# Third stage joined to the second, inverse transforms of a pair on quarters of the array, two stores a pair

## The chip, the cores and the metric

The kernel runs on the eight cores of one Trainium2 chip. Each core works on its half of one image's tiles, with no exchange between cores. The metric is the device time in microseconds (us) of the slowest core. The five engines are named as in the profile: PE is TensorE (PEld its weight loads), DVE is VectorE, ACT is ScalarE, POOL is GpSimd, SP is SyncE, which here only issues transfers.

## The reference

Two layers, each a group norm (32 groups of 6 channels), a 192x192 channel mix and a per-channel filter in the 8x8 patch frequency domain, added to the input:

```python
def conv(x, w_proj, fft_filter):                 # L0_conv_ref and L1_conv_ref
    y = jnp.einsum('oc,bchw->bohw', w_proj, x)
    yp = y.reshape(b, c, H // 8, 8, W // 8, 8).transpose(0, 1, 2, 4, 3, 5)
    f = jnp.fft.rfft2(yp) * fft_filter
    return jnp.fft.irfft2(f, s=(8, 8))           # back to b, c, H, W
x = x + conv(_gn(x), L0_w_proj, L0_fft_filter)   # x: (4, 192, 256, 256) float32
x = x + conv(_gn(x), L1_w_proj, L1_fft_filter)
```

Everything but the two norms is linear, and is the same for each patch: at each of the 34 real frequencies (64 slots, cosines and sines) the two layers are one 192x192 matrix. The kernel makes those matrices and applies them.

## The kernel before, in words

Three stages, each a block of its own (`with nc.Block()`), with a wait of all engines for one another between two of them.

**Stage 1** (to some 345 us) reads the whole image as `x_gram`, transforms it into the patch frequencies and sums the products of channels at each frequency (`moments`, in `region`). From these come the means and variances of both norms.

**Stage 2** (to some 450 us on the quickest cores) makes the matrices, for 17 groups of two frequencies. Its *quad loop* (L821 to L835) multiplies the first layer's weights with the moments of group g: `quadA` (L825, L827), and `quadB`, which is two float32 matmuls with 64 columns of weights, each to its own half of the partitions (L831), and one with the weights `wqb` (L832). DVE multiplies the results with `foldA` and `foldB` and sums them (L925); two groups may be in flight (`quad_taken`). Then the variance of the second norm gives R1, DVE makes `rhs`, and the *both loop* (L844 to L873) multiplies the two layers' matrices: L855 full, L857 with 64 rows, L859 with 64 columns, L861 with 64 of each, two matmuls in each line. ACT and DVE round the results to a float16 half and its remainder (L803, L804, L977, L979), times `wscale`. That scale needs an upper bound, which DVE makes from row maxima that PE turns (L866) and spreads (L873) inside the both loop. At the end PE issues the first four pieces of stage 3.

**Stage 3** applies the matrices to the core's four tiles of 128 patch pairs. For a tile:
- 24 *pieces* (L676: four f32 matmuls 128x128 each) transform the input `xin`; ACT rounds a piece to its high half (L1088 or, for a piece of both channel halves, two of L1093), DVE makes the low half (L1183). Four pieces may be in flight (`psF`, PSUM banks 4 to 7).
- *mix* (L1142, 320 f16 matmuls in 32 units): the product with the matrices, copied out to `mixed` by DVE and ACT by turns (L1213, L1117), through banks 0 to 3.
- 24 *quads*: four transposes of `mixed` (L1157, `turn`), an ACT copy to `tring` (L1114), one f32 matmul 128x512 with `inv_sb`, the inverse transform (L1164, `invert`), and a DVE product to `staged` (L1222). After two quads SP stores 512 KB.

`steps` sets the order for all engines: piece p of tile t, then quad p - LAG of tile t - 1 (LAG is 3), with the inverse of the quad before it; then the mix of tile t. So tile 0 has pieces and the mix alone, and behind the last mix stand 24 quads without pieces. A queue is in order on each engine, and only semaphores join them. SP's queue holds loads of `xin` and stores in the same order.

Of the kernel before, what the change touches and what calls it, by code (L numbers as in the profile page):

```python
# [73 lines left out]
TWINS = ((0, 4), (4, 8), (8, 12), (12, GROUPS_K))  # L74

# [7 lines left out]
LAG = 3  # L83
XIN = 3
STAGED = 5
TRING = 3
# [13 lines left out]
def build(nc, x_gram, x_patch, weights, filters, filter_rows, fwd, inv, ident, gmats, out):  # L100
    ctx = ExitStack()
    with ctx:
# [8 lines left out]
        inv_sb = sb("inv_sb", [P, P])  # L111
# [19 lines left out]
        def pair(i):  # L131
# [36 lines left out]
        max_made, max_turned, max_diag, max_ready, bound_made = (  # L168
            sem(n) for n in ("max_made", "max_turned", "max_diag", "max_ready", "bound_made"))
# [9 lines left out]
        t_ready, t_taken, inv_ready, o_done = sem("t_ready"), sem("t_taken"), sem("inv_ready"), sem("o_done")  # L179
# [97 lines left out]
        with nc.Block() as block:  # L277
# [9 lines left out]
            def _(act):  # L287
# [44 lines left out]
                for t in range(TILES):  # L332
# [8 lines left out]
                    if t == 0:  # L341
                        for dst, src in ((wts[:], weights),
                                         (filt[:].rearrange("p l h w -> p l (h w)"), filters), (inv_sb[:], inv), (gm[:], gmats)):
                            act.dma_start(dst, src).then_inc(const_in, 16)
                    act.wait_ge(dc_ready, t + 1)
# [119 lines left out]
            def _(dve):  # L465
# [24 lines left out]
                def filters_by_frequency(part):  # L490
                    flat = filt[:].rearrange("p l h w -> p l (h w)")
                    if part == 0:
                        dve.wait_ge(const_in, 16 * 4)
# [173 lines left out]

        def forward(pe, t, p):

            n, (u, h) = t * PIECES + p, divmod(p, 3)  # L670
# [12 lines left out]
        wqb = sb("wqb", [P, CA], to=mem2)  # L683
# [6 lines left out]
        wscale = sb("wscale", [P, 2], to=mem2)  # L690
        w0r = sb("w0r", [P, 2, CH], to=mem2)
# [37 lines left out]
        ps_max, ps_maxbc = psm[0:8, 256:384], psm[:, 400:408]  # L729
# [4 lines left out]
        with nc.Block() as block:  # L734
# [46 lines left out]
            def _(act):  # L781
# [15 lines left out]
                act.activation(ROOT, VE, ACT.Sqrt).then_inc(root1_done, 1)  # L797

# [13 lines left out]
            def _(pe):  # L812
# [8 lines left out]
                for g in range(GROUPS_K):  # L821
# [8 lines left out]
                    for i in range(2):  # L830
                        pe.matmul(dst[CB * i:CB * i + CB, :], wpt[:, 0, CA:CH], a_row(2 * g + i), start=True, stop=False)  # L831
                    pe.matmul(dst[:, CA:CH], wqb[:], CBk[:, g, CA:CH], start=False, stop=True).then_inc(quad_ready, 1)  # L832
                    if g == 1:
                        pe.wait_ge(means2_made, 1)
                        matvec(pe, ps_wm, wpt[:, 0, :], wpt[:, 2, :], means2[:, 0, :], means2[:, 1, :]).then_inc(carried_ready, 1)  # L835
                    if g == 4:
                        pe.wait_ge(mean1_made, 1)
                        group_mean(pe, ps_gm1, MEAN1).then_inc(mean1_grouped, 1)

                pe.wait_ge(var1_made, 1)  # L840
                group_mean(pe, ps_gv1, VAR).then_inc(var1_grouped, 1)

                pe.wait_ge(fold_made, GROUPS_K)  # L844
                for g in range(GROUPS_K):
# [17 lines left out]
                    if g == 0:  # L863

                        pe.wait_ge(max_made, 1)
                        pe.transpose(ps_max, maxes[:], ident_sb[:, 0:P]).then_inc(max_turned, 1)  # L866
# [5 lines left out]
                        pe.wait_ge(max_diag, 1)  # L872
                        pe.matmul(ps_maxbc, ones[0:8, :], diag8[:], start=True, stop=True).then_inc(max_ready, 1)  # L873
# [7 lines left out]
            def _(dve):  # L881
# [8 lines left out]
                def reciprocal_root(r, root_done, eps_made, grouped):  # L890
                    link(dve, dve.tensor_scalar(VE, grouped, EPS, None, ALU.add))
                    dve.sem_inc(eps_made, 1)
                    dve.wait_ge(root_done, 1)
# [14 lines left out]
                for i in range(2):  # L908
                    rows = cols = slice(CB * i, CB * i + CB)
                    ins = dve.tensor_scalar(wqb[rows, cols], w0t[rows, 1, CA:CH], R0[rows, 1:2], None, ALU.mult)  # L910
# [7 lines left out]
                dve.tensor_tensor(R0INV, VE, R0, ALU.mult)  # L918
# [7 lines left out]

                for g in range(GROUPS_K):
# [9 lines left out]
                    for i in range(2):  # L937
# [4 lines left out]
                            acc[:, 1, g:g + 1]).then_inc(quad_taken, 1)  # L942
                    if g == 3:
# [22 lines left out]
                reciprocal_root(R1, root1_done, var1_eps, ps_gv1)  # L966
# [20 lines left out]
                dve.tensor_reduce(maxes[:, 4:5], R1, AX.X, ALU.max)  # L987
                dve.tensor_reduce(maxes[:, 5:6], R0INV, AX.X, ALU.max).then_inc(max_made, 1)
                make_rhs(0)
                make_rhs(1)  # L990
                dve.wait_ge(max_turned, 1)
                link(dve, dve.tensor_reduce(max8[:], ps_max, AX.X, ALU.max))
                dve.tensor_scalar(diag8[:], ident_sb[0:8, 0:8], max8[:], None, ALU.mult).then_inc(max_diag, 1)
                make_rhs(2)
                dve.wait_ge(max_ready, 1)
                link(dve, dve.tensor_copy(bound[:, 0:8], ps_maxbc))
                w0g0, w1r1, gain1, inv_r0, top = (bound[:, j:j + 1] for j in (0, 2, 3, 5, 6))
                link(dve, dve.tensor_tensor(w0g0, w0g0, bound[:, 1:2], ALU.mult))
                link(dve, dve.scalar_tensor_tensor(out=w1r1, in0=w1r1, scalar=bound[:, 4:5], in1=gain1, op0=ALU.mult, op1=ALU.mult))
                link(dve, dve.scalar_tensor_tensor(out=top, in0=w0g0, scalar=float(CH), in1=inv_r0, op0=ALU.mult, op1=ALU.add))  # L1000
                link(dve, dve.tensor_tensor(inv_r0, inv_r0, w0g0, ALU.add))
                link(dve, dve.scalar_tensor_tensor(out=top, in0=top, scalar=w1r1, in1=inv_r0, op0=ALU.mult, op1=ALU.add))
                link(dve, dve.tensor_scalar(top, top, TINY, 1.0 / MAT_BOUND, ALU.max, ALU.mult))
# [309 lines left out]
```

## Time and profile before

| | us |
|---|---|
| three runs: median, lowest, highest | 811.63, 811.44, 884.26 |
| the profiled execution's own time | 815.38 |
| its slowest core (core 3), first to last instruction | 813.6 |
| its quickest core (core 2) | 785.4 |
| core 3: PE, DVE, ACT, POOL busy | 760.6, 548.3, 433.6, 148.5 |

### The profile page before, as it was taken

What the parts mean: (1) busy time and instruction counts of PE and PEld (TensorE: products, weight loads), DVE (VectorE), ACT (ScalarE), POOL (GpSimd) and SP (SyncE); (2) the same over time, 40 slices, a digit from 0 to 9 for tenths busy, and PEclk for the clock granted to TensorE, in tenths of its full rate; (3) what the DMA queues carried; (4) which work ended last, traced back from release to release, by engine and by line L of the source; (5) the groups of instructions that cost most, each with busy time, mean ns of one, the idle gap of its engine ahead of it and who ended that gap; (6) DMA issues with size and microseconds to landing.
All of it is one profiled execution on the core that took longest, in us unless ns stands there. A gap on an engine that the chain in (4) does not pass through costs nothing. (4 is left out here: it accounts for less than half of the span.)

```text
span 813.6 us, 17124 instructions; the slowest of 8 cores (785.4 to 813.6 us)
## 1 busy us (share of the span) xinstructions
PE 760.6 (93%) x6813; PEld 664.1 (82%) x6813; DVE 548.3 (67%) x1333; ACT 433.6 (53%) x905; POOL 148.5 (18%) x150
## 2 busy tenths in 40 slices
PE   4989989999999999789969988999999999999997
PEld 4889989999999999766645567987798779877964
DVE  3978878788878888956445758357735773577344
ACT  4867597667575816081002458267626762676243
POOL 2305050505050515652013500000000000000000
PEclk9999999999999999955557999999999999999999
DMA  8997356455473100087001347027612761263025
GB/s 256 330 312 211 137 144 194 128 185 174 139 201 112 53 2 1 2 249 159 1 0 24 88 133 233 2 84 266 212 61 91 259 222 51 97 254 145 12 108 203
DMA packets 36062, 112.63 MB, mean 138 GB/s; under 512 B 3216, under 2 KB 13200, under 8 KB 35856
## 3 DMA queue, kind: packets, MB, share of 16 engines
q1 hardware_dynamic: 35120, 109.92, 42.4%
q10 hardware_dynamic: 864, 1.62, 0.7%
q8 instruction: 55, 0.90, 0.5%
q14 instruction: 23, 0.19, 0.1%
HBM read 83.02 MB, written 25.17 MB: 133 GB/s over the span
## 5 line engine op out<-in xcount | busy, mean ns | idle before, releaser
L392 PE MATMUL ps<-fwd_scale,xring 128*128 128x128 f32 x1344 | 155.2, 278 | 3.5 <-DVE high_low L526 3.5
L392 PEld LDWEIGHTS ps<-fwd_scale,xring 128*128 128x128 f32 x1344 | 153.0, 194 | 4.0 <-issue 4.0
L312 ACT ACTIVATE high_low<-ps 128x504 f16<-128x504 f32 x192 | 108.7, 590 | 79.6 <-PE ps L460 44.7
L526 DVE SCALAR_TENSOR_TENSOR high_low<-high_low,ps 128x504 f16<-128x504 f16 x192 | 128.0, 669 | 0.0
L1183 DVE SCALAR_TENSOR_TENSOR high_low<-ps,small,high_low 64x504 f16<-64x504 f32 (+1 forms) x128 | 93.9, 740 | 49.5 <-ACT high_low L1093 35.2
L676 PEld LDWEIGHTS ps<-fwd_sb,xin 128*128 128x128 f32 x768 | 97.2, 194 | 33.2 <-issue 32.8
L363 POOL TENSOR_SCALAR region<-high_low 128x504 f16<-128x504 f16 x64 | 92.1, 1468 | 131.8 <-ACT high_low L312 131.8
L1142 PEld LDWEIGHTS ps<-region,high_low 128*128 128x128 f16 x1280 | 107.0, 99 | 5.2 <-DVE high_low L1183 3.3
L452 PE MATMUL ps<-high_low 128*128 128x192 f16 x512 | 107.5, 248 | 3.9 <-DVE high_low L526 2.9
L1142 PE MATMUL ps<-region,high_low 128*128 128x192 f16 x1280 | 107.8, 248 | 3.1 <-DVE high_low L1183 3.1
L454 PE MATMUL ps<-high_low 128*128 128x192 f16 x512 | 107.4, 248 | 0.0
L676 PE MATMUL ps<-fwd_sb,xin 128*128 128x128 f32 x768 | 99.2, 279 | 4.7 <-DVE high_low L1183 4.6
L1164 PE MATMUL ps<-wts,inv_sb 128*128 128x512 f32 x192 | 98.9, 600 | 3.2 <-ACT wts L1114 2.5
L625 DVE SCALAR_TENSOR_TENSOR region<-ps,tscale,region 128x512 f32<-128x512 f32 x119 | 87.5, 748 | 19.3 <-PE ps L460 19.3
L453 PE MATMUL ps<-region,high_low 128*128 128x64 f16 x512 | 99.1, 194 | 0.0
L300 ACT ACTIVATE junk<-xring 128x1024 f16<-128x1024 f32 x84 | 87.8, 1046 | 1.2 <-DMA xring<-x_gram 1.1
L1222 DVE TENSOR_SCALAR staged<-ps,small 128x512 f32<-128x512 f32 x96 | 71.5, 747 | 20.3 <-PE ps L1164 19.7
L1213 DVE COPY mixed<-ps 128x384 f32<-128x384 f32 x64 | 34.8, 544 | 60.8 <-PE ps L1142 60.8
L1117 ACT COPY mixed<-ps 128x384 f32<-128x384 f32 x64 | 30.6, 478 | 79.8 <-PE ps L1142 79.8
L1114 ACT COPY wts<-ps 128x512 f32<-128x512 f32 x96 | 55.9, 587 | 24.5 <-PE ps L1157 24.0
L1157 PEld LDWEIGHTS ps<-ident_sb,mixed 128*128 128x128 f32 x384 | 52.4, 189 | 15.7 <-issue 13.2
L1157 PE MATMUL ps<-ident_sb,mixed 128*128 128x128 f32 x384 | 58.0, 274 | 0.6 <-issue 0.6
(214 smaller groups left out, 1048.0 us busy)
## 6 DMA issues: line engine op xcount, KB each, us to landing
xring<-x_gram SPq DMA_DIRECT2D x96, 512.0 KB, 6.4
xin<-x_patch SPq DMA_DIRECT2D x32, 768.0 KB, 5.9
out<-staged SPq DMA_DIRECT2D x48, 512.0 KB, 3.0
high_low<-filter_rows SPq DMA_DIRECT2D x1, 3840.0 KB, 26.1
region<-WBp SPq DMA_DIRECT2D x12, 192.0 KB, 3.5
high_low<-filter_rows SPq DMA_DIRECT2D x2, 960.0 KB, 23.3
wts<-weights ACTq DMA_DIRECT2D x1, 1024.0 KB, 10.7
region<-WBp SPq DMA_DIRECT2D x4, 240.0 KB, 4.1
```

The source lines that it names most:

```text
L312: act.activation(high[:, 1:, first:first + CHB], psD[b % 4].rearrange("p (q a s) -> p s (q a)", a=2, s=SLOTS)[:, 1:, :], ACT.Copy, scale=1 ...
L363: pool.tensor_scalar(half_b[:, 1:, cols], high[:, 1:, CA + CHB * b:CA + CHB * (b + 1)], 0.5, None, ALU.mult).then_inc(half_ready, 1)
L392: mm = pe.matmul(psD[b % 4][:, P * q:P * (q + 1)], xring[:, i % XRING, 4 * (b % 2) + q, :], fwd_scale[:, t % 2, :] if t else fwd_chunk[:, ...
L452: pe.matmul(dst, high[:, s, 0:CA], high[:, s, :], start=(s == slots[0]), stop=False)
L453: pe.matmul(dst[:, CA:CH], low[:, s, 0:CA], half_b[:, s, :], start=False, stop=False)
L454: pe.matmul(dst, high[:, s, 0:CA], low[:, s, :], start=False, stop=(s == slots[-1]))
L526: dve.scalar_tensor_tensor(out=low[:, 1:, cols], in0=high[:, 1:, cols], scalar=-1.0 if b < B_BANKS else -2.0, in1=v[:, 1:, :], op0=ALU.mul ...
L676: mm = pe.matmul(psF[n % 4][:, q * P:(q + 1) * P], xin[:, part % XIN, q, CA * h:CA * h + CA], fwd_sb[:], start=True, stop=True)
L1142: mm = pe.matmul(psM[i % 4][:, CH * j:CH * j + CH], xs[:, s, :], wt, start=(n == 0), stop=(n == len(todo) - 1))
L1157: mm = pe.transpose(psT[:, m % 2, TILE * j:TILE * (j + 1)], flat[:, QUAD * c + j::CH // 2], ident_sb[:, 0:P])
L1164: pe.matmul(psO[:, m % 2, :], inv_sb[:], tring[:, m % TRING, :], start=True, stop=True).then_inc(inv_ready, 1)
L1183: return dve.scalar_tensor_tensor(out=o, in0=v, scalar=r, in1=h, op0=ALU.mult, op1=ALU.subtract)
```

## The change

- **Quad loop.** `quadB` is three matmuls with 128 columns of weights instead of two with 64 and one with 128: `wqb` gets three layers, the first two padded with the weights of the other half's place left at zero.
- **The bound of the second stage.** The row maxima are turned and spread inside the quad loop (behind groups 1 and 5, DVE's part behind groups 2 and 8), no longer inside the both loop. In place of the greatest R1 the kernel takes the lowest group variance: PE sums the groups (`ps_groups`, four small matmuls) behind the variance, DVE takes the minimum, ACT its root.
- **Join.** Stage 3 is in stage 2's block, so no engine waits for all others ahead of it. The mix's banks are 4 to 7, shared with the pieces.
- **Pieces.** Order in a part is 2, 0, 1, so that a tile ends on a piece of one channel half; the high half's semaphore counts both half instructions.
- **Quads.** The transposes of two quads (a pair) stand ahead of the inverse of the pair before: ACT copies the even quad, DVE the odd. The inverse of a pair is four f32 matmuls of 64 rows and 64 columns, 512 wide, on the four quarters of the array, to two banks; ACT finishes one bank, DVE the other; each half is stored by itself (256 KB, rows of 2 KB). LAG is 2; the last inverse of a tile stands behind the second unit of the next mix.

```diff
-LAG = 3
+LAG = 2
+LATE_INVERSE = 1
-TRING = 3
+TRING = 4
...
+        def piece_of(p):
+            return p // 3, (2, 0, 1)[p % 3]
...
                     for i in range(2):
-                        pe.matmul(dst[CB * i:CB * i + CB, :], wpt[:, 0, CA:CH], a_row(2 * g + i), start=True, stop=False)
-                    pe.matmul(dst[:, CA:CH], wqb[:], CBk[:, g, CA:CH], start=False, stop=True).then_inc(quad_ready, 1)
+                        pe.matmul(dst, wqb[:, i, :], a_row(2 * g + i), start=(i == 0), stop=False)
+                    pe.matmul(dst[:, CA:CH], wqb[:, 2, :], CBk[:, g, CA:CH], start=False, stop=True).then_inc(quad_ready, 1)
...
                 group_mean(pe, ps_gv1, VAR).then_inc(var1_grouped, 1)
+                for cols, first, dst in ((0, 0, ps_groups[:, 0:22]), (2, 4, ps_groups[:, 22:GROUPS])):
+                    for r in range(2):
+                        mm = pe.matmul(dst, VAR[:, r:r + 1].to_broadcast([P, P]), gm[:, cols + r, first:P:CPG][:, 0:dst.shape[-1]],
+                                       start=(r == 0), stop=(r == 1))
+                mm.then_inc(groups_ready, 1)
...
-        with nc.Block() as block:
             @block.sync
...
-        psM = [ps[:, i, 0:UNIT * CH] for i in range(4)]
+            psM = [ps[:, 4 + i, 0:UNIT * CH] for i in range(4)]
...
+            def stage(t):
+                if t == 0:
+                    for p in range(PIECES):
+                        yield "piece", p
+                    return
+                for p in range(LAG if t < OWN else 0):
+                    yield "piece", p
+                for q in range(QUADS):
+                    yield "turn", (t - 1) * QUADS + q
+                    if q + LAG < PIECES and t < OWN:
+                        yield "piece", q + LAG
+                    if q % 2 and q >= 3:
+                        yield "invert", (t - 1) * PAIRS_Q + q // 2 - 1
+                if t == OWN:
+                    yield "invert", t * PAIRS_Q - 1
...
+                def store(n):
+                    by_half = out[n // CHUNKS, n % CHUNKS].rearrange("(a p) (h q) n -> a h p (q n)", a=2, h=2)
+                    for a, done in enumerate((o_even, o_odd)):
+                        sp.wait_ge(done, n + 1)
+                        sp.dma_start(by_half[a], staged[:, n % STAGED, a]).then_inc(
+                            o_out[n % STAGED], 16)
...
-                def invert(m):
-                    pe.wait_ge(t_taken, m + 1)
-                    if m >= 2:
-                        pe.wait_ge(o_done, m - 1)
-                    pe.matmul(psO[:, m % 2, :], inv_sb[:], tring[:, m % TRING, :], start=True, stop=True).then_inc(inv_ready, 1)
+                def invert(n):
+                    pe.wait_ge(t_even_taken, n + 1)
+                    pe.wait_ge(t_odd_taken, n + 1)
+                    if n:
+                        pe.wait_ge(o_even, n)
+                        pe.wait_ge(o_odd, n)
+                    for h in range(2):
+                        for a in range(2):
+                            rows, cols = slice(SLOTS * a, SLOTS * (a + 1)), slice(SLOTS * h, SLOTS * (h + 1))
+                            mm = pe.matmul(psO[cols, a, :], inv_sb[rows], tring[rows, (2 * n + h) % TRING, :], start=True, stop=True)
+                    mm.then_inc(inv_ready, 1)
+
+                def piece(t, p):
+                    if t and p < 4:
+                        pe.wait_ge((mix_even, mix_odd)[p % 2], UNITS // 2 * t - 1 + p // 2)
+                    forward(pe, t, p)
```

On PE, the first group of the quad loop, before:

```order
L825 MATMUL ps<-region,wpt 128x384
L827 MATMUL ps<-region,wpt 128x64 x2
L831 MATMUL ps<-region,wpt 64x192 x2
L832 MATMUL ps<-region,wqb 128x64
L825 MATMUL ps<-region,wpt 128x384
```

and after:

```order
L843 MATMUL ps<-region,wpt 128x384
L845 MATMUL ps<-region,wpt 128x64 x2
L849 MATMUL ps<-region,wqb 128x192 x2
L850 MATMUL ps<-region,wqb 128x64
L843 MATMUL ps<-region,wpt 128x384
```

The two matmuls of 64 columns have become two of 128; their number is the same.

On PE, from the end of stage 2 to the first quads of tile 1, before (L676 are pieces, L1142 the mix, L1157 transposes, L1164 the inverse):

```order
L861 MATMUL ps<-rhs,foldB 64x192 x2
L676 MATMUL ps<-fwd_sb,xin 128x128 x16
L734 UNCONDITIONAL_BRANCH
L1119 UNCONDITIONAL_BRANCH
L676 MATMUL ps<-fwd_sb,xin 128x128 x80
L1142 MATMUL ps<-region,high_low 128x192 x320
L676 MATMUL ps<-fwd_sb,xin 128x128 x16
L1157 MATMUL ps<-ident_sb,mixed 128x128 x4
L676 MATMUL ps<-fwd_sb,xin 128x128 x4
L1157 MATMUL ps<-ident_sb,mixed 128x128 x4
L1164 MATMUL ps<-wts,inv_sb 128x512
L676 MATMUL ps<-fwd_sb,xin 128x128 x4
```

and after, from the mix on (L689 pieces, L1227 transposes, L1240 the inverse of a pair):

```order
L1212 MATMUL ps<-region,high_low 128x192 x320
L689 MATMUL ps<-fwd_sb,xin 128x128 x8
L1227 MATMUL ps<-ident_sb,mixed 128x128 x4
L689 MATMUL ps<-fwd_sb,xin 128x128 x4
L1227 MATMUL ps<-ident_sb,mixed 128x128 x4
L689 MATMUL ps<-fwd_sb,xin 128x128 x4
L1227 MATMUL ps<-ident_sb,mixed 128x128 x4
L689 MATMUL ps<-fwd_sb,xin 128x128 x4
L1227 MATMUL ps<-ident_sb,mixed 128x128 x4
L689 MATMUL ps<-fwd_sb,xin 128x128 x4
L1240 MATMUL ps<-wts,inv_sb 64x512 x4
L1227 MATMUL ps<-ident_sb,mixed 128x128 x4
```

Two pieces instead of four stand between the mix and the first transposes, and one set of four small inverse matmuls replaces two large ones in every two quads.

## Rows read from the trace of the kernel before

**Rows 1.** Spans and mean granted clock of two cores, profiled execution.
```profile
core 0: 786.5 us, clock 0.971
core 3: 813.6 us, clock 0.935
```
**Rows 2.** Windows, core 0 then core 3: PE, PEld, DVE, ACT, POOL busy, PEclk, DMA, GB/s.
```profile
380.00:390.00 10.00, 10.00 (x66) 6.81 (x65) 9.18 (x55) 0.00 (x0) 0.00 (x0) 1.00 0.01 2
...
380.00:390.00 10.00, 10.00 (x36) 6.63 (x35) 6.84 (x40) 0.00 (x0) 0.00 (x0) 0.50 0.02 5
```
**Rows 3.** PE in the quad loop, core 3, then core 0: start, us, instruction.
```profile
383.73 1.59 PE L825 MATMUL ps<-region,wpt 128*128 128x384 f32 x2
...
386.00 0.91 PE L831 MATMUL ps<-region,wpt 128*64 128x192 f32 x4
386.84 0.69 PE L832 MATMUL ps<-region,wqb 128*128 128x64 f32 x2
387.32 1.59 PE L825 MATMUL ps<-region,wpt 128*128 128x384 f32 x2
...
382.75 0.86 PE L825 MATMUL ps<-region,wpt 128*128 128x384 f32 x2
...
383.94 0.55 PE L831 MATMUL ps<-region,wpt 128*64 128x192 f32 x4
384.41 0.43 PE L832 MATMUL ps<-region,wqb 128*128 128x64 f32 x2
384.68 0.86 PE L825 MATMUL ps<-region,wpt 128*128 128x384 f32 x2
```
**Rows 4.** DVE behind the last product of the quad loop, core 0, then core 3.
```profile
395.69 0.26 DVE L962 TENSOR_REDUCE small<-acc 128x2 f32<-128x102 f32 x1
...
417.45 0.26 DVE L962 TENSOR_REDUCE small<-acc 128x2 f32<-128x102 f32 x1
```
**Rows 5.** PE in the both loop, core 0, at clock 1.00.
```profile
413.84 0.92 PE L855 MATMUL ps<-rhs,foldA 128*128 128x192 f32 x4
414.69 0.59 PE L857 MATMUL ps<-rhs,foldB 64*128 64x192 f32 x4
...
415.69 0.54 PE L861 MATMUL ps<-rhs,foldB 64*64 64x192 f32 x4
416.16 0.92 PE L855 MATMUL ps<-rhs,foldA 128*128 128x192 f32 x4
```
**Rows 6.** PE's first pieces behind the both loop, core 0, then core 3.
```profile
447.45 3.84 PE L676 MATMUL ps<-fwd_sb,xin 128*128 128x128 f32 x32
...
473.29 3.84 PE L676 MATMUL ps<-fwd_sb,xin 128*128 128x128 f32 x32
```
**Rows 7.** DVE from stage 2 to the first pieces, core 0.
```profile
449.03 0.41 DVE L979 SCALAR_TENSOR_TENSOR WBp<-ps,wscale,WBp 128x192 f16<-128x192 f32 x1
454.43 1.47 DVE L1183 SCALAR_TENSOR_TENSOR high_low<-ps,small,high_low 128x504 f16<-128x504 f32 x2 [5.00 <-ACT high_low L1088]
```
**Rows 8.** Chain that ended last, core 3, tile 2: start, us, what.
```profile
588.43 26.40 PE ps L1142 x320
...
622.94 0.86 PE ps L1164 x2
...
625.13 0.86 PE ps L1164 x2
...
669.34 26.40 PE ps L1142 x320
```
**Rows 9.** PE in the last tile's quads, core 0.
```profile
752.43 0.60 PE L1157 MATMUL ps<-ident_sb,mixed 128*128 128x128 f32 x4
...
753.73 0.60 PE L1157 MATMUL ps<-ident_sb,mixed 128*128 128x128 f32 x4
```
**Rows 10.** DVE in stage 3, page's groups: xcount | busy us, mean ns | idle before.
```profile
L1183 DVE SCALAR_TENSOR_TENSOR high_low<-ps,small,high_low 64x504 f16<-64x504 f32 (+1 forms) x128 | 93.9, 740 | 49.5 <-ACT high_low L1093 35.2
...
L1222 DVE TENSOR_SCALAR staged<-ps,small 128x512 f32<-128x512 f32 x96 | 71.5, 747 | 20.3 <-PE ps L1164 19.7
```

More of the change, by code:

```diff
@@ L925, in product @@
                     return dve.tensor_tensor_reduce(out, now, fold, factor, 0.0, ALU.mult, ALU.add, accum_out=total)
+                w0g0, w1g1, inv_r0, top = (bound[:, j:j + 1] for j in (0, 2, 5, 6))
                 for g in range(GROUPS_K):
@@ L1030, in build @@
-        centA = sb("centA", [P, TILE])
-        centB = sb("centB", [P, HALF])
-        psM = [ps[:, i, 0:UNIT * CH] for i in range(4)]
-        psT, psO = ps[:, 0:2, :], ps[:, 2:4, :]
-        def steps():
-            for t in range(OWN + 1):
-                for p in range(PIECES + LAG):
-                    if p < PIECES and t < OWN:
-                        yield "piece", t, p
-                    if p >= LAG and t:
-                        yield "quad", t, p - LAG
-                yield "tile", t, 0
@@ new lines, in finish @@
+                def finish(n):
+                    act.wait_ge(inv_ready, n + 1)
+                    if n >= STAGED:
+                        act.wait_ge(o_out[n % STAGED], 32 * (n // STAGED))
+                    act.activation(staged[:, n % STAGED, 0, :], psO[:, 0, :], ACT.Copy, scale=FIN[:, 1:2]).then_inc(o_even, 1)
+                for t in range(OWN + 1):
+                    for kind, i in stage(t):
+                        if kind == "piece":
+                            take(t, i)
+                        elif kind == "turn":
+                            turn_taken(i)
+                        else:
+                            finish(i)
+                    if t < OWN:
+                        take_dc(t)
+                        for kind, i in mixing(t):
+                            if kind == "invert":
+                                finish(i)
+                            elif i % 2:
+                                act.wait_ge(mix_ready, UNITS * t + i + 1)
+                                act.copy(*unit_views(i)).then_inc(mix_odd, 1)
@@ L1166, in _ @@
[L1166 to L1178 removed]
+                    mm.then_inc((t_even_ready, t_odd_ready)[m % 2], 1)
@@ new lines, in _ @@
+                for t in range(OWN + 1):
+                    for kind, i in stage(t):
+                        if kind == "piece":
+                            take(t, i)
+                        elif kind == "turn":
+                            turn_taken(i)
+                        else:
+                            finish(i)
+                    if t < OWN:
+                        for kind, i in mixing(t):
+                            if kind == "invert":
+                                finish(i)
+                            elif i % 2 == 0:
+                                if i == 2:
+                                    take_dc(t)
+                                leave_unit(t, i)
```

296 lines of the change are left out of this document (159 added, 137 removed).

## The prediction

> **What bounds the kernel now.** I read the cores first, since the metric is the slowest of eight. In the profiled execution core 0 takes 786.5 us and core 3 takes 813.6, at mean clocks of 0.971 and 0.935 [rows 1]. So 27 us of the time are a matter of one core's clock, not of the work. The windows say where: from 380 to 390 us PE is busy for all 10 us on both cores, but core 0 is granted 1.00 (2.4 GHz) and core 3 0.50 (1.2 GHz), and core 3 gets 36 matmul records done where core 0 does 66 [rows 2]. This is the quad loop. Its timeline has the price: a group takes 387.32 - 383.73 = 3.59 us on core 3 and 384.68 - 382.75 = 1.93 on core 0 [rows 3]. The loop's last product is summed at 417.45 on core 3 and at 395.69 on core 0, 21.8 us apart, and the first pieces stand at 473.29 and 447.45, 25.8 apart [rows 4, 6].
>
> In stage 3 both cores run at 1.00, and the chain of waits is nearly all PE. From one mix to the next it is 669.34 - 588.43 = 80.9 us, of which 26.4 are the mix; a step of transposes, piece and inverse takes 625.13 - 622.94 = 2.19, so 24 of them are 52.6 and 1.9 are waits at the tile's ends [rows 8]. Without a piece the step is 753.73 - 752.43 = 1.30 [rows 9], so a piece costs 0.89; the inverse is 0.86, and four transposes are the remaining 0.44. DVE is the next engine: 93.9 us of low halves over 96 pieces is 0.98 a piece, and a product to `staged` takes 0.75 [rows 10], so it works 1.73 us in a step of 2.19. PE bounds.
>
> **The inverse of a pair.** Before, two matmuls: 1.72 us. Now four, on quarters of the array. If all four stream side by side, they need what one needs, 0.86. The trace shows two at a time: L861, two matmuls of 64 rows, 64 columns and 192 wide, takes 416.16 - 415.69 = 0.47 us, where L855, two full ones of the same width, takes 414.69 - 413.84 = 0.85 [rows 5]. One matmul of this width streams 0.86 x 192 / 512 = 0.32, so the set costs 0.15 more than its streaming. Going back to full width, L832 takes 0.27 for 64 columns [rows 3], so I allow 0.27 for the edges. That makes 0.86 + 0.15 + 0.27 = 1.28 us a pair; the bounds are 1.01 (no edges) and, with two at a time, 2 x 0.86 + 0.42 = 2.14. I take 1.28, since L861 shows full overlap as far as it goes. Saved: 0.44 a pair, 12 pairs a tile, 5.3 us.
>
> The four copies and finishes are shared by ACT and DVE now, and could take PE's place. DVE has in a pair 2 x 0.98, a copy (0.75, as the product of that size) and one product, 0.75: 3.46 us. PE has 2 x (0.44 + 0.89) + 1.28 = 3.94. So DVE fits, with 0.5 to spare. `psO` is no longer double: the next set waits for both finishes, but one pair of steps stands between, 2.66 us, against some 0.2 of wait, 0.75 of product and up to 0.75 of what stands ahead of it on DVE. It hides. If it doesn't, the pair goes back towards 4.39.
>
> Waits at a tile's ends: of 1.9 us I take 1.0 off, since the last piece is now of one channel half (one low half instead of two, 0.74 less) and the transposes, the last pair's inverse of the set before and two quads of transposes cover it; 0 and 1.9 are the bounds. The late inverse is one of the 12. A tile with pieces: 5.3 + 1.0 = 6.3 us less, three times: **-18.9**.
>
> **Last tile.** 12 pairs at 2.60 before. Now 0.88 + 1.28 = 2.16 of PE work, but the next set waits for the finish of the last: 1.01 of streaming, 0.2, 0.75 and 0.2 again is also 2.16. I take 2.20, so **-4.8**; the ends are 0 and -7 (1.01 for a set). The tail behind it (a product, a store of half the size) I leave as it was.
>
> **The join.** On core 0 DVE ends stage 2's last rounding at 449.03 + 0.41 and begins its first low half at 454.43: 5.0 us of wait [rows 7], and the four pieces had long been issued (447.45 + 3.84) [rows 6]. Without the block's end ACT goes on to the first piece at once. From there DVE sets the pace of tile 0's 24 pieces, so what it gains at the start reaches the mix. I take 4.8 of the 5.0, and 0.7 for the shorter last piece: **-5.5** (-2 to -6).
>
> **The quad loop.** The number of matmuls stays; two of 64 columns become two of 128 in each group. At clock 1.00 the pair took 0.47 us for 0.32 of streaming and switched shape twice; the new two stream 0.64 without a switch. That is 0.17 more in the row and some 0.25 less at the edges: nothing, 17 times. At 0.50 the pair took 386.84 - 386.00 = 0.84, the new two 1.28: up to 0.35 more a group with what the edges give back, +6 us in all. What counts is the clock. The shape of the work is the only thing in the loop that the change alters, and the evidence is this: core 0 got 1.00 back in the middle of this loop and core 3 did not, with the same instructions; both have it in stage 3, where pieces are full width. So the loop stands at the edge of what brings the clock back, and full-width weights move it to the side of the pieces. I take it that every core has the clock back as early as core 0 or a little earlier: 21.8 less 1 us for a later start of the loop, plus 1.2 for the earlier return: **-22**. Of the further 4.0 us between the two cores up to the first pieces [rows 4, 6] I take **-3**: the both loop begins cold everywhere, and how long differs by core.
>
> The Trainium skill ("TensorE: Matmul & The Clock Gate", Part 1) says that the gate follows how busy PE has been recently. By that rule, with PE busy 10.00 of 10 us, core 3 would have had 1.00 long before; the trace disagrees [rows 2], and this is why I look to the shape.
>
> **The bound's new place.** PE loses two small matmuls and their waits in the both loop (-0.7), DVE's chain of eight small steps goes from between the first groups, where PE had work anyway, and PE gets four small matmuls behind the variance, with a reduction and a step on DVE, all on the path to `rhs`: some 1.2 us. **+0.5** (-1 to +2).
>
> **Sum.** -18.9 - 4.8 - 5.5 - 22 - 3 + 0.5 = -53.7 us. On the profiled execution that gives 815.4 - 53.7 = 761.7; the median of the runs is 3.8 us lower, and gives 811.6 - 53.7 = **758 us**. With the bounds of the single terms the forecast's own range is 746 to 770. A measurement of this kernel tells about 2% from no change, which is 16 us.
>
> **Rivals.**
> 1. *The clock stays at 0.50 in the quad loop on some core.* For it: PE never idles there now and still isn't granted more, and only some cores recover; the width may have nothing to do with it. Against it: everything full width in the trace has the clock. Then -22 and -3 go and +6 comes: 758 + 31 = 789. By the skill's rule above the width would not matter either, and the time would be this one.
> 2. *The four inverses stream only two at a time.* The trace never shows four. Then 2.14 a pair instead of 1.28, 48 pairs: +41, 799 us, within 2% of before.
> 3. *DVE or the stores hold stage 3.* DVE has 3.46 of 3.94 us, and rows of 2 KB replace rows of 4 KB while loads run too. A pair at 4.39 as before, 36 pairs: +16, 774.
> 4. *Slower: the four inverses run one after another.* Place: `invert`, between two sets of transposes. Price: 4 x 0.86 + 0.42 = 3.86 a pair, +124, 882 us. It turns slower than before once a set costs 1.28 + 53.7 / 48 = 2.4 us. L861 speaks against it [rows 5].
> 5. *The clock falls in the last tile.* Transposes are then 0.88 of 2.2 us, against 0.44 of 1.30 before, where it stayed. The last tile's 26 us would double at most: some +20, 778. The skill's page ("TensorE: Matmul & The Clock Gate", Part 4) says that transposes do not count as PE-busy in the same way, and that would bring this about.
>
> **How the numbers follow.** Forecast 0.66; rival 1 0.11, rival 2 0.10, rival 3 0.07, rival 4 0.04, rival 5 0.02. Faster by over 2% is all but rivals 2 and 4, 0.86, less 0.01 for mixtures: 0.85. Within 2%: rival 2 and that, 0.11. Slower: rival 4, 0.04. The range takes in the forecast and rivals 1, 3 and 5, which hold 0.86, with the forecast's own low end: 746 to 790.
>
> **What would show it.** In the profile after: all cores within some 3 us of each other and the quad loop at 1.00 from about 360 us; a group of it at some 1.9 us; no wait of 5 us ahead of the first low half; mix to mix 74.6 us; a set of four inverses near 1.3 us from start to the next transposes, its records starting together; 2.2 us a pair in the last tile. A core still at 0.50 up to 415 us, a set of over 2 us, or PE waiting for DVE in every pair would each prove its step wrong.

## The result, and the profile after

| | us |
|---|---|
| before: median, lowest, highest of 4 runs | 811.54, 809.80, 884.26 |
| after: median, lowest, highest of 4 runs | 1064.94, 1053.48, 1076.92 |
| ratio, 95% interval | 1.300, 1.293 to 1.306 |

The change makes the kernel 30% slower. The forecast was 758 us in a range of 746 to 790. It missed in sign and by 307 us.

In two of the four runs, the profiled one among them, cores 4 and 5 had a lower clock in stage 1 and ended some 20 to 30 us behind the others, as happens in some runs of any of these kernels, and the ratio and the comparisons below leave such runs out. In them the changed kernel counts with 1053.48 and 1053.85 us. The page of the profile is that of its slowest core, core 4 (1075.1 us), and its rows on the whole span show first where the time is. The windows and timelines of this section are those of core 3 (1043.2 us). These are the DMA's busy share in 40 slices, in tenths of the 16 engines, then GB/s, then the chain of waits by engine and line:

```profile
DMA  9974527267200380146032221322212221111111
GB/s 281 326 217 119 162 95 212 70 192 208 69 2 2 90 220 1 39 112 210 7 116 77 103 104 52 123 83 103 95 62 103 103 78 52 52 52 51 51 51 48
...
DMA out<-staged 14%; DMA xin<-x_patch 11%; PE ps L1212 7%; SPq L1107 5%; PE ps L689 5%; DVE high_low L1268 2%; PE ps L1240 2%; PE ps L1227 2%; DVE junk L956 1%; PE ps L885 1%; PE ps L887 1%; PE ps L889 1%; PE ps L891 1%; PE ps L843 1%; PE ps L849 1%
```

Transfers head the chain, and yet the DMA row shows 1 to 3 tenths from the first stores on, and in the last tile 1 tenth and a flat 51 GB/s. At the start of stage 1 the same rows show 9 tenths and 281 to 326 GB/s. Everybody waits for transfers while most of the engines' time is idle, so I looked for a cause that keeps the stores on few engines. A window in the last tile gives the number:

```profile
core 3: us, PE busy (x) PEld busy (x) DVE busy (x) ACT busy (x) POOL busy (x), PEclk, DMA share, GB/s
...
920.00:1040.00 120.00, 23.41 (x96) 10.20 (x96) 8.90 (x14) 7.65 (x13) 0.00 (x0) 0.50 0.13 51
```

0.13 of 16 engines is the time of two. They move 51 GB/s, some 25.6 each. Who waits for them is in the timeline of the same stretch:

```profile
930.00 0.69 ACT L1174 ACTIVATE staged<-ps,small 128x512 f32<-128x512 f32 x1 [9.53 <-DMA out<-staged]
930.01 0.75 DVE L1316 TENSOR_SCALAR staged<-ps,small 128x512 f32<-128x512 f32 x1 [9.35 <-DMA out<-staged]
...
940.24 0.69 ACT L1174 ACTIVATE staged<-ps,small 128x512 f32<-128x512 f32 x1 [9.09 <-DMA out<-staged]
```

A pair takes 940.24 - 930.00 = 10.24 us. PE works for 3.9 of them at the clock of 0.50 that the window shows, and for 2.1 at full clock (run 3). The 10.24 us are the pair's 512 KB at 51.2 GB/s. The loads suffer with the stores, as they would if each has a share on every engine, the two busy ones too. In the page's groups (busy, mean ns | idle before, releaser) the pieces wait 119 us for `xin`, and a load takes 15.2 us to land (before: 5.9):

```profile
L689 PE MATMUL ps<-fwd_sb,xin 128*128 128x128 f32 x768 | 115.4, 305 | 119.8 <-DMA xin<-x_patch 119.4
...
L1316 DVE TENSOR_SCALAR staged<-ps,small 128x512 f32<-128x512 f32 x48 | 35.9, 748 | 109.1 <-DMA out<-staged 105.3
...
xin<-x_patch SPq DMA_DIRECT2D x32, 768.0 KB, 15.2
```

What runs 1, 2 and 4 then show to be the cause stands in one line of the diff: the store's pattern `"(a p) (h q) n -> a h p (q n)"` has an outermost size of 2, where the store before had the 128 rows outermost. The Trainium skill ("DMA: Bandwidth & Descriptors", section "Why a DMA increments its semaphore by 16 and not by 1") states that a transfer is spread over the largest number up to 16 that divides the slowest dimension, if it isn't of size 1, of both patterns, and under "Rules for kernel authors" to put a multiple of 16 outermost. The trace agrees: 2 and a share of 0.13.

Two other parts of the change did what was forecast, in the same profile. The quad loop on core 3 ran at full clock, a group in 383.96 - 381.99 = 1.97 us (core 3 before: 3.59, [rows 3]). DVE went from stage 2's last rounding straight to the first low halves (core 0 before: 5.0 us of wait, [rows 7]):

```profile
381.99 0.86 PE L843 MATMUL ps<-region,wpt 128*128 128x384 f32 x2
382.69 0.56 PE L845 MATMUL ps<-region,wpt 128*128 128x64 f32 x4
383.08 0.87 PE L849 MATMUL ps<-region,wqb 128*128 128x192 f32 x4
383.79 0.33 PE L850 MATMUL ps<-region,wqb 128*128 128x64 f32 x2
383.96 0.86 PE L843 MATMUL ps<-region,wpt 128*128 128x384 f32 x2
...
445.90 0.41 DVE L1028 SCALAR_TENSOR_TENSOR WBp<-ps,wscale,WBp 128x192 f16<-128x192 f32 x1
446.38 9.02 DVE L1268 SCALAR_TENSOR_TENSOR high_low<-ps,small,high_low 64x504 f16<-64x504 f32 x12
```

### The profile page after: what moved, and what is told of

Its sections match the earlier page's. It is cut to its first block, busy times and chain, and to the rows that moved or that the text cites. A ratio compares the mean times of both kernels' runs of the same rounds, so it can differ in the third digit from the quotient of the medians.

```text
span 1075.1 us, 17608 instructions; the slowest of 8 cores (1043.2 to 1075.1 us)
## 1 busy us (share of the span) xinstructions
PE 783.4 (73%) x7013; PEld 684.8 (64%) x7013; DVE 549.1 (51%) x1338; ACT 440.6 (41%) x906; POOL 150.0 (14%) x150
## 4 chain that ended last, share of the span: by engine, by line
DMA 25%; PE 21%; SPq 6%; DVE 5%; ACT 2%; issue 1%; POOL 0%; ACTq 0%; DVEq 0%
DMA out<-staged 14%; DMA xin<-x_patch 11%; PE ps L1212 7%; SPq L1107 5%; PE ps L689 5%; DVE high_low L1268 2%; PE ps L1240 2%; PE ps L1227 2%; DVE junk L956 1%; PE ps L885 1%; PE ps L887 1%; PE ps L889 1%; PE ps L891 1%; PE ps L843 1%; PE ps L849 1%
## 5 line engine op out<-in xcount | busy, mean ns | idle before, releaser
L689 PE MATMUL ps<-fwd_sb,xin 128*128 128x128 f32 x768 | 115.4, 305 | 119.8 <-DMA xin<-x_patch 119.4
L689 PEld LDWEIGHTS ps<-fwd_sb,xin 128*128 128x128 f32 x768 | 106.8, 218 | 122.9 <-DMA xin<-x_patch 121.7
L1268 DVE SCALAR_TENSOR_TENSOR high_low<-ps,small,high_low 128x504 f16<-128x504 f32 (+1 forms) x128 | 94.7, 742 | 171.8 <-ACT high_low L1150 147.9
L401 PE MATMUL ps<-fwd_scale,xring 128*128 128x128 f32 x1344 | 167.5, 291 | 1.2 <-DVE high_low L535 1.2
L401 PEld LDWEIGHTS ps<-fwd_scale,xring 128*128 128x128 f32 x1344 | 165.3, 207 | 1.5 <-issue 1.5
L461 PE MATMUL ps<-high_low 128*128 128x192 f16 x512 | 114.8, 259 | 3.9 <-DVE high_low L535 2.9
L463 PE MATMUL ps<-high_low 128*128 128x192 f16 x512 | 114.4, 257 | 0.0
L1240 PE MATMUL ps<-wts,inv_sb 64*64 64x512 f32 x384 | 68.1, 787 | 52.7 <-DVE staged L1316 52.7
L1316 DVE TENSOR_SCALAR staged<-ps,small 128x512 f32<-128x512 f32 x48 | 35.9, 748 | 109.1 <-DMA out<-staged 105.3
L1227 PEld LDWEIGHTS ps<-ident_sb,mixed 128*128 128x128 f32 x384 | 54.3, 197 | 47.2 <-issue 41.6
L1174 ACT ACTIVATE staged<-ps,small 128x512 f32<-128x512 f32 x48 | 33.0, 688 | 119.8 <-DMA out<-staged 105.0
L1227 PE MATMUL ps<-ident_sb,mixed 128*128 128x128 f32 x384 | 67.7, 312 | 1.4 <-issue 0.6
## 6 DMA issues: line engine op xcount, KB each, us to landing
xin<-x_patch SPq DMA_DIRECT2D x32, 768.0 KB, 15.2
```

What stands on the lines that cost most here:

```text
L401: mm = pe.matmul(psD[b % 4][:, P * q:P * (q + 1)], xring[:, i % XRING, 4 * (b % 2) + q, :], fwd_scale[:, t % 2, :] if t else fwd_chunk[:, ...
L461: pe.matmul(dst, high[:, s, 0:CA], high[:, s, :], start=(s == slots[0]), stop=False)
L463: pe.matmul(dst, high[:, s, 0:CA], low[:, s, :], start=False, stop=(s == slots[-1]))
L689: mm = pe.matmul(psF[n % 4][:, q * P:(q + 1) * P], xin[:, part % XIN, q, CA * h:CA * h + CA], fwd_sb[:], start=True, stop=True)
L1227: mm = pe.transpose(psT[:, m % 2, TILE * j:TILE * (j + 1)], flat[:, QUAD * c + j::CH // 2], ident_sb[:, 0:P])
L1240: mm = pe.matmul(psO[cols, a, :], inv_sb[rows], tring[rows, (2 * n + h) % TRING, :], start=True, stop=True)
```

## The experiments

Theory A: the outermost size of 2 confines each store to two of the sixteen DMA engines. Its first rival, B: rows of 2 KB in place of 4 KB are slow. What further letters stand for is said in the expectations; in runs 6 and 7, "theory C" is the width of the weights as what brings the clock back. Ratios are to the kernel before, run beside each, with 95% intervals.

### 1. Stores by quarters

```diff
-                        sp.dma_start(by_half[a], staged[:, n % STAGED, a]).then_inc(
+                        for h in range(2):
+                            sp.dma_start(by_half[a, h], staged[SLOTS * h:SLOTS * (h + 1), n % STAGED, a]).then_inc(
...
```

> The changed kernel, but each store of 256 KB is issued as two of 64 rows, so that the outermost size of a store is 64 and no longer 2. Rows stay 2 KB. Theory A (a store whose outermost size is 2 runs on two of the sixteen DMA engines, and that is the whole loss): DMA share in the last tile well above 0.13, stage 3 bound by PE again, 750 to 775 us. Theory B (rows of 2 KB and twice as many store packets are too slow while loads run): no better than 1000 us. Theory C (the single psO pair and the shared copies hold stage 3, the stores only follow): above 850 us.

773.33 us (771.31 to 775.11), ratio 0.951 (0.944 to 0.958). The same bytes in the same 2 KB rows, 64 rows outermost, take 773.3 instead of 1053.7 us, 280 less. A holds, and B falls, and so does that expectation's C (the single `psO` and the shared copies). The DMA's share in the last tile is 0.84, and a 128 KB store lands in 2.7 us:

```profile
740.00:768.00 28.00, 16.48 (x128) 8.50 (x120) 11.91 (x17) 9.77 (x16) 0.00 (x0) 0.86 0.84 197
...
out<-staged SPq DMA_DIRECT2D x192, 128.0 KB, 2.7
```

### 2. The kernel before with an outermost size of 2

```diff
-                        sp.dma_start(out[m // CHUNKS, m % CHUNKS], staged[:, m % STAGED]).then_inc(o_out[m % STAGED], 16)
+                        sp.dma_start(out[m // CHUNKS, m % CHUNKS].rearrange("(p a) q n -> a p (q n)", a=2),
+                                     staged[:, m % STAGED].rearrange("p q n -> p (q n)")).then_inc(o_out[m % STAGED], 16)
```

> The kernel before with one edit: the store writes row 2p + a instead of row 64a + p, so that its outermost size is 2. Same 512 KB, same 4 KB rows, same number of stores; the output's rows stand in another order, so it is not the reference's. Theory A: a store takes some 10 us instead of 3.0, 12 in a tile are 123 us against a tile of 81, so tiles 1 to 3 cost some 40 us more each and the last some 90: 1000 to 1060 us. Theory B: no change, 805 to 818 us.

1063.09 and 1064.60 us in the two of five runs that can be compared (the others 1073.69 to 1088.73), ratio 1.308 (1.291 to 1.325), a little above the 1000 to 1060 expected. Nothing of the change is in it but the outermost size, its rows are 4 KB, and it comes within 10 us of the changed kernel's time. A window at its end reads alike:

```profile
960.00:1040.00 80.00, 24.87 (x52) 12.19 (x52) 8.45 (x12) 4.69 (x8) 0.00 (x0) 0.59 0.13 53
```

### 3. Plain output

The output is declared in the order in which it is stored, two blocks of 128 rows for each pair, and put in order on the host; two stores a pair as in the change, 128 outermost.

```diff
-                    by_half = out[n // CHUNKS, n % CHUNKS].rearrange("(a p) (h q) n -> a h p (q n)", a=2, h=2)
+                    by_half = out[n // CHUNKS, n % CHUNKS]
...
-    out = nc.dram_tensor("out", (OWN, CHUNKS, P, CPAIRS, TILE), F32, kind="ExternalOutput").ap()
+    out = nc.dram_tensor("out", (OWN, CHUNKS, 2, P, QUAD * TILE), F32, kind="ExternalOutput").ap()
...
```

> The changed kernel with the output declared as two blocks of 128 rows of 2 KB, so that a store is 128 plain rows and the order is put right on the host. Two stores a pair as in the changed kernel, not four. Theory A: as e1, 750 to 775 us, within 3 us of it. Theory B: no better than 1000 us. If e1 is slower than this by over 5 us, the number of issues on SP costs as well.

766.59 us (766.33 to 767.62), ratio 0.943 (0.935 to 0.951). This is the change without its fault, 8.6 us above the forecast; below it is called the plain kernel. It takes 6.7 us less than run 1, more than the 3 expected; the last section has what SP's issues have to do with it. The chain of waits on core 3 has, in the mixes of tiles 1, 2 and 3 and two pairs of tile 1:

```profile
519.23 1.02 PE ps L1240 x8
523.12 1.02 PE ps L1240 x8
...
557.78 1.76 PE ps L1212 x20
...
631.58 1.76 PE ps L1212 x20
...
705.38 1.76 PE ps L1212 x20
```

A pair takes 3.89 us and a tile 73.8 (before: 80.9, [rows 8]).

### 4. An outermost size of 4

The plain kernel with each block's rows interleaved in four groups of 32, so that the store's outermost size is 4.

```diff
-                    by_half = out[n // CHUNKS, n % CHUNKS]
+                    by_half = out[n // CHUNKS, n % CHUNKS].rearrange("a p h f -> a h p f")
...
-    out = nc.dram_tensor("out", (OWN, CHUNKS, 2, P, QUAD * TILE), F32, kind="ExternalOutput").ap()
+    out = nc.dram_tensor("out", (OWN, CHUNKS, 2, P // 4, 4, QUAD * TILE), F32, kind="ExternalOutput").ap()
...
```

> The plain-output kernel with each block written with its rows in another order (four groups of 32 rows interleaved), so that the store's outermost size is 4 and its rows are still 2 KB. Theory A (a transfer is spread over as many engines as its outermost size lets it, and one engine moves 25 to 26 GB/s): four engines, 103 GB/s, 5.1 us for a pair's 512 KB where PE needs 3.9: stores bound stage 3; 48 pairs take 245 us from 519 on, 768 at the least, and with the loads on the same engines 775 to 800; the DMA's share at the end 0.25. Rival: it is the order of the rows in memory or any pattern of three sizes that is slow, not the outermost size: as the changed kernel, 1065.

834.50 to 837.25 us in three of five runs (the others 856.2 and 856.3), ratio 1.024 (1.014 to 1.033). The mechanism came out as A has it, and the rival, 1065 us, falls. Twice the engines move twice as much, 102 GB/s at a share of 0.26 in the last tile:

```profile
770.00:820.00 50.00, 20.49 (x129) 9.64 (x128) 11.92 (x17) 9.81 (x17) 0.00 (x0) 0.72 0.26 102
```

The time is 35 to 37 us above the top of my range; I had only guessed what the loads add. A count by engine comes nearer. A pair puts 512 KB of stores on 4 engines, 128 KB each, and beside it 512 KB of loads on 16, 32 KB each; 160 KB at 25.6 GB/s is 6.4 us, and 5.1 in the last tile, where no loads run: 36 x 6.4 + 12 x 5.1 = 292 us. Core 3 takes 831.3 - 514.19 = 317 us from its first set of inverses to its end. The same count for two engines is 288 KB, 11.5 us in the tiles with loads and 10.2 in the last, 538 us in all, and core 3 of the changed kernel takes 1043.2 - 507.88 = 535. So the count is right for two engines and 25 us short for four, where not every pair is bound by its stores: from 760 to 780 us, about the last mix, the rate is 60 GB/s.

### 5. Two full inverses a pair

```diff
-                        for a in range(2):
-                            rows, cols = slice(SLOTS * a, SLOTS * (a + 1)), slice(SLOTS * h, SLOTS * (h + 1))
-                            mm = pe.matmul(psO[cols, a, :], inv_sb[rows], tring[rows, (2 * n + h) % TRING, :], start=True, stop=True)
+                        mm = pe.matmul(psO[:, h, :], inv_sb[:], tring[:, (2 * n + h) % TRING, :], start=True, stop=True)
...
```

`inv_sb` is full again, and a store takes one quad's columns with the 128 rows outermost.

> The changed kernel, but a pair's inverse is two full f32 matmuls 128x512, as before the change, with the same order of transposes and pieces; stores are 128 rows of 2 KB (outermost size 128). Theory A with the set of four at the 1.21 us that the trace after shows: 1.72 - 1.21 = 0.5 us more a pair, 48 pairs, some 20 to 24 us above e3, so 775 to 797 us. If the quarter inverses bring nothing: within 5 us of e3.

794.35 to 795.86 us in three of four runs (the fourth 813.27), ratio 0.978 (0.969 to 0.986), 28.6 us more than the plain kernel; 20 to 24 were expected. Its pair in the chain takes 520.48 - 516.08 = 4.40 us:

```profile
516.08 1.72 PE ps L1237 x4
...
520.48 1.72 PE ps L1237 x4
```

The set of four is worth 0.51 us a pair in the tiles with pieces (36 pairs, 18) and more in the last tile, where a pair takes 2.93 us instead of 2.11: the next set waits for the finish of a set that is twice as long (12 pairs, 10).

### 6. The narrow quad loop put back (measured twice)

The plain kernel with L831 of before in place of the two 128-column matmuls.

```diff
-                        pe.matmul(dst, wqb[:, i, :], a_row(2 * g + i), start=(i == 0), stop=False)
+                        pe.matmul(dst[CB * i:CB * i + CB, :], wpt[:, 0, CA:CH], a_row(2 * g + i), start=True, stop=False)
```

> The plain-output kernel (766.6 us) with the quad loop's two 64-column matmuls of before put back, all else as after. Theory C (the width of the weights in that loop brings the clock back): some cores stay at 0.50 through the loop as on cores 3, 4, 6 and 7 of the kernel before, and the slowest core is 20 to 25 us later: 787 to 792. Rival: the width has nothing to do with it, and 'before' loses its clock for another reason (the bound's place, the join): within 3 us of 767.

> The kernel with the narrow quad loop once more beside an undisturbed chip: its one comparable run gave 787.1, 20.5 more than the plain kernel, with six of its cores at 0.50 for most of the loop. Theory C: 785 to 792 again. Rival: within 3 us of 767.

Of the first four runs one can be compared, 787.10 us (the others 788.35 to 841.30); of the second four two, 784.47 and 788.97 (the others 805.65 and 806.15), ratio 0.964 (0.951 to 0.977). That is 18 to 22 us more than the plain kernel. Runs 8 and 9, measured beside the first, keep the wide loop and take 765.5 to 767.5. In the first's profile, in the window from 380 to 390 us, cores 0, 2, 3, 4, 5 and 6 are at 0.50 and cores 1 and 7 at 0.84 and 0.90. Cores 1 and 7 end at 763.4 and 762.2, the others between 776.1 and 785.3. Cores 0 and 1:

```profile
380.00:390.00 10.00, 10.00 (x35) 6.50 (x35) 7.02 (x43) 0.00 (x0) 0.00 (x0) 0.50 0.01 2
...
380.00:390.00 10.00, 10.00 (x52) 6.63 (x52) 9.23 (x55) 0.00 (x0) 0.00 (x0) 0.84 0.15 39
```

### 7. The wide quad loop alone in the kernel before (measured twice)

```diff
-                        pe.matmul(dst[CB * i:CB * i + CB, :], wpt[:, 0, CA:CH], a_row(2 * g + i), start=True, stop=False)
-                    pe.matmul(dst[:, CA:CH], wqb[:], CBk[:, g, CA:CH], start=False, stop=True).then_inc(quad_ready, 1)
+                        pe.matmul(dst, wqb[:, i, :], a_row(2 * g + i), start=(i == 0), stop=False)
+                    pe.matmul(dst[:, CA:CH], wqb[:, 2, :], CBk[:, g, CA:CH], start=False, stop=True).then_inc(quad_ready, 1)
...
```

The three layers of `wqb`, and two more products of DVE that fill them ahead of the loop, come with it.

> The kernel before with the wide quadB alone (one part of the change by itself). Theory C: every core has the clock back by about 360 us, 22 to 25 us less than before: 787 to 790. Rival: only with the bound's new place or with the join: within 5 us of before.

> Before with the wide quadB alone, once more: its one comparable run gave 791.7, and its four undisturbed cores took 783.8 to 787.2 us. Theory C: 787 to 792 and a ratio of 0.970 to 0.977. Rival: within 5 us of before.

Each time only one run can be compared, 791.67 us of ten (the others 806.87 to 814.32) and 793.23 of four (the others 811.54 to 815.86). Before took at least 812.05 and 811.82 beside them, so the edit gives 19 to 20 us or more. No interval goes with that, and it rests on the profiles as much as on the times. In both profiles all eight cores stand at 1.00 from 380 to 390 us, and in the second the loop's last product on core 3 is summed at 393.13 (before: 417.45, [rows 4]):

```profile
380.00:390.00 10.00, 10.00 (x64) 8.68 (x63) 8.63 (x50) 0.00 (x0) 0.00 (x0) 1.00 0.00 1
...
393.13 0.26 DVE L963 TENSOR_REDUCE small<-acc 128x2 f32<-128x102 f32 x1
```

### 8. The block boundary put back

The plain kernel with a block of its own for stage 3.

```diff
+        if True:
             mem2.close()
...
+            block2 = nc.Block()
+            block = block2.__enter__()
             @block.sync
...
+            block2.__exit__(None, None, None)
```

> The plain-output kernel with the block boundary between stages 2 and 3 put back, so that all engines wait for one another there. The prediction gave the join 5.5 us (0.7 of it to the piece order, which stays): 771.4. Rival: the twin copies ahead of the first load of xin in SP's queue set the pace of tile 0 anyway, as the plain kernel's chain shows (a wait of 7.2 us for that load), and the boundary is worth under 3 us: 767 to 769.5.

767.54 and 766.15 us in the two of six runs that can be compared (the others 787.22 to 871.51), ratio 0.944 (0.940 to 0.948), against 766.6 without the boundary. The rival holds. The join can't be seen in the time. Both traces on core 3, first with the boundary, then the plain kernel, first pieces, next pieces and mix of tile 0:

```profile
451.87 3.84 PE L689 MATMUL ps<-fwd_sb,xin 128*128 128x128 f32 x32
460.19 22.08 PE L689 MATMUL ps<-fwd_sb,xin 128*128 128x128 f32 x160 [4.49 <-DVE high_low L1271]
484.61 2.57 PE L1215 MATMUL ps<-region,high_low 128*128 128x192 f16 x29 [2.34 <-DVE high_low L1271]
```
```profile
452.36 6.62 PE L689 MATMUL ps<-fwd_sb,xin 128*128 128x128 f32 x56
459.13 2.02 PE L689 MATMUL ps<-fwd_sb,xin 128*128 128x128 f32 x16 [0.15 <-DVE high_low L1268]
464.96 10.93 PE L689 MATMUL ps<-fwd_sb,xin 128*128 128x128 f32 x80 [3.80 <-DMA xin<-x_patch]
476.04 5.01 PE L689 MATMUL ps<-fwd_sb,xin 128*128 128x128 f32 x40 [0.15 <-DVE high_low L1268]
483.40 3.81 PE L1212 MATMUL ps<-region,high_low 128*128 128x192 f16 x24 [2.34 <-DVE high_low L1268]
```

With the boundary PE waits 4.49 us at 460 (3.78 there in before). Without it PE runs on to the first part that isn't loaded and waits 3.80 there. From the first piece to the mix it is 32.74 us with and 31.04 without: 1.7 us gained.

### 9. The bound's old place

The plain kernel with the row maxima turned and spread inside the both loop again, and DVE's eight steps between the first right-hand sides.

```diff
-                    if g == 1:
-                        pe.wait_ge(max_made, 1)
-                        pe.transpose(ps_max, maxes[:], ident_sb[:, 0:P]).then_inc(max_turned, 1)
...
                     if g == 0:
+                        pe.wait_ge(max_made, 1)
+                        pe.transpose(ps_max, maxes[:], ident_sb[:, 0:P]).then_inc(max_turned, 1)
```

> The plain-output kernel with the row maxima turned and spread inside the both loop again, the lowest variance kept. In the plain kernel most cores stay at 0.50 in the both loop until 416 to 419 us, where cores 0, 2 and 5 of the kernel before have 1.00 back at 406 to 407, and the first pieces stand 5 us later than core 0's of before. If the bound's new place is the reason, this kernel is 3 to 5 us faster: 762 to 764. Rival: the place does not matter, and the kernel is 0.5 to 2 us slower for the two small matmuls and their waits: 767 to 769.

765.47 and 766.38 us in the two of six runs that can be compared (the others 779.47 to 871.02), ratio 0.943 (0.939 to 0.947). That is up to 1.1 us below the plain kernel, neither the 3 to 5 of the one case nor the loss of the other: the place makes next to no difference. In its profile core 3 still stands at the low level until 418.5 us, as in the plain kernel (418.6).

### 10. A version that keeps the output's layout

```diff
+                                there = out[n // CHUNKS, n % CHUNKS - 1:n % CHUNKS + 1, to, QUAD * h:QUAD * (h + 1)].rearrange(
+                                    "c p q n -> p c (q n)")
+                                here = staged[rows, n % STAGED - 1:n % STAGED + 1, a]
...
```

> A version that keeps the output's layout: the changed kernel with stores whose outermost size is 64 (64 slots, two pairs of quads, rows of 2 KB: 256 KB each, still two for a pair), six buffers instead of five, the last two pairs stored as in the kernel of quarters, and the last twin copies issued behind the second load of stage 3. If the 7 us between the kernel of quarters (773.3) and the plain one (766.6) are SP's issues in the last tile (four of some 0.65 us for each 2.11 us pair), they go: 766. If the load behind the twin copies is what tile 0 waits for (3.8 us there), it comes sooner: 762 to 764 in all. Rival: the stores of four single halves at the end keep SP late, or six buffers of two pairs hold the finishes up: 770 to 775.

767.95 to 771.25 us in four of seven runs (the others 788.23 to 789.12), ratio 0.943 (0.934 to 0.952). It beats before by 5.7% with the output as it was. It lies between the plain kernel and the quarters, and the interval of its ratio overlaps those of both, so what fewer issues on SP are worth isn't settled by it. The load moved ahead of the twin copies gained nothing. The next load, now behind them, is what PE waits for (3.52 us at 469.49 on core 1), and from the first piece to the mix it is 482.95 - 450.86 = 32.1 us.

## Why the prediction was wrong

**The step that failed** is the cost of the stores. The prediction says of the last tile's end "(a product, a store of half the size) I leave as it was", and rival 3 has the stores hold stage 3 through "rows of 2 KB" at +16 us. I looked at the length of a row and at the number of stores, and not at which size stands outermost in the new pattern. Rows of 2 KB cost nothing that runs 1 and 3 show. The outermost size of 2 costs 1053.7 - 773.3 = 280 us, where the forecast had nothing and rival 3 had 16. It is shown from both sides (runs 1 and 2) and in its dose (run 4). A reason to look was in reach: stage 3 stores 24 MB on each core in some 260 us, so it needs nearly 100 GB/s in the mean, and no row of before showed a store with less than 128 rows outermost.

**The chances.** Slower had 0.04, all of it on the inverses. I gave no case to a store that isn't spread.

**The other steps,** read from the plain kernel (run 3) against before, core 3 in both:

| step | forecast | measured |
|---|---|---|
| quad loop's end: 417.45 to 395.47 | -22 | -22.0 |
| from there over the both loop to the first pieces: 55.8 to 56.9 | -3, and +0.5 for the bound's place | +1.1 |
| first pieces to mix: 32.5 to 31.0 | -5.5 | -1.4 |
| three tiles: 82.7, 80.9, 80.9 to 74.4, 73.8, 73.8 | -18.9 | -22.5 |
| last mix to the end: 63.4 to 59.1 | -4.8 | -4.3 |
| sum, core 3's span 813.6 to 764.5 | -53.7 | -49.1 |

- *Inverse.* The four do stream side by side: 1.02 us from a set's start to the transposes, whose first four then take 0.55 instead of 0.44. With 0.10 more on the piece ahead of it, a set adds 3.89 - 2 x 1.33 = 1.23 to its pair, where I had 1.28. In 36 pairs that is 1.8 of the 3.6 us by which the tiles beat the forecast; the waits at the tiles' ends give the rest.
- *Quad loop.* Right in its size, and the edit is shown to be the cause from both directions: the narrow pair in the plain kernel costs 18 to 22 us (run 6), the wide pair in before gives some 20 (run 7). Rival 1 falls. The edit does two things at once: the weights are full width, and the pair takes 0.71 us at 1.00 where the narrow two, side by side, took 0.47 [rows 3]. Which of the two brings the clock back wasn't separated, so that it is the width, as the prediction has it, is argued.
- *The join.* Sized wrong by 4. The 5 us wait of core 0's DVE went, as I said (on core 3, PE's wait there was only 3.78), but I didn't ask what is late next: the fourth load of `xin`, which SP issues once part 0 is free and behind the last twin copies.
- *The both loop.* Wrong in sign, by 3.6 us. On core 3 of the plain kernel the low level lasts to 418.6 us and on its cores 4 and 6 to 408; on cores 0, 2 and 5 of before it lasts to 406 or 407. The bound's place doesn't decide it (run 9), and even in the second profile of run 7 some cores come back at 404 us and others at 412 to 416. What decides it was not tried further and stays open.
- *Clock in the last tile.* Rival 5 falls: the plain kernel has 0.99 from 735 to 764 us, with eight transposes in 1.10 of each 2.11 us. In the changed kernel the 0.50 of that stretch goes with the waits (PE busy 23.41 of 120 us); it isn't what costs the time, since a pair is 10.24 us with 3.9 us of PE.

```profile
735.00:764.00 29.00, 24.50 (x184) 13.29 (x184) 17.11 (x24) 13.96 (x23) 0.00 (x0) 0.99 0.58 218
```

## What to carry to other kernels

For each transfer that an edit touches, write down the outermost size of both patterns beside the bytes and the row length. A small one (a half, a parity) kept most of the DMA engines idle here; put the partitions outermost, or issue the parts one by one. In a profile the sign is a chain that waits for a transfer while the DMA's share is low and its rate flat: here 0.13 for two of sixteen engines, 0.26 for four. When a wait goes, look for what is issued late behind it before counting its whole length.

## What the runs showed of the hardware

- One DMA engine moved some 25.6 GB/s of stores, with the number of engines taken from the busy share: 51 GB/s by two (share 0.13) and 102 GB/s by four (0.26), with rows of 2 KB; 53 GB/s by two with rows of 4 KB.
- Loads beside such stores landed late: 15.2 us in the changed kernel and 25.0 in run 2 instead of 5.9, and 9.3 with the four engines of run 4.
- Four f32 matmuls of 64 rows, 64 columns and 512 wide on the four quarters of the array took 1.02 us, where one full matmul of that width takes 0.86; the transposes behind them and the piece ahead took 0.21 more than elsewhere.
- From 380 to 390 us, with two matmuls of 64 columns side by side among the six of a group, PE was busy for all 10 us and stood at 0.50 on four of eight cores (before) and on six (run 6's first profile). With two of 128 columns in their place all eight stood at 1.00 (both profiles of run 7, and the plain kernel).
- SP's issues seem to count in a short pair. With four stores for each 2.11 us of PE work the 19 issues that the trace merges at the end take 12.29 us, 0.65 each, and core 3's span ended 769.1 - 758.3 = 10.8 us after its last product (run 1), against 764.5 - 761.3 = 3.2 with two (plain kernel).
